# Layer 1's feed-forward moved into the rounds of its attention, row transposes in fp32, and the experts' first rows fetched one block earlier

## The chip, the cores and the metric

The kernel runs on one core of a Trainium2 chip. The metric is the device time of one execution in microseconds (us). Three runs of the kernel before gave 663.92, 665.23 and 666.76 us; the median is 665.23 us.

## The reference

The program is two gated layers over `x` of 16 batches of 256 tokens of 128 numbers. Each layer is a cross-attention to `ctx_1024` (16 x 64 rows) and a mixture of experts. What matters here is the end of layer 0 and all of layer 1:

```python
x = x + tanh(g_xattn[0]) * L0_xattn(layernorm(x), ctx)
x = x + tanh(g_ffn[0])   * L0_ffn(layernorm(x))      # shared expert + top 3 of 15 experts per token
x = x + tanh(g_xattn[1]) * L1_xattn(layernorm(x), ctx, ctx)
x = x + tanh(g_ffn[1])   * L1_ffn(layernorm(x))

# L1_xattn: 8 heads of 16, each head sees every eighth key
scores = where(mask, -1e30, Q K^T / 4); attn = softmax(scores); out = (attn V) Wo + bo

# L1_ffn: the first token of a batch chooses 2 of 8 experts for the whole batch
_, idx = top_k(x[:, 0, :] @ Wr + br, 2)
h = gelu(x W1[idx] + b1[idx]); o = h W2[idx] + b2[idx]; sum over the two / 2
```

## The kernel before

The 4096 tokens lie in SBUF as `X`, 32 tiles of 128 tokens. A **group** is four tiles (512 tokens, two batches), so there are NQ = 8 groups, numbered `n`; a batch is `b` or, in layer 1's feed-forward before, `n` too. Matmul operands of the feed-forwards are split into a high and a low fp16 half, and three matmuls replace one. The engines are ordered by semaphores alone; in each block of code each engine has its own list, and between blocks all engines meet at a barrier.

Ahead of the place that changes: the shared expert of layer 0 (`shared_hidden`, `shared_outputs`, L772 to L792, for six of the eight groups), then the 62 blocks of 256 rows of the 15 experts (L1191 to L1310). For these SP reads table words into registers (`words`), then loads each block's rows with a transposing DMA out of `sorted_rows` (L1207) into one of eight buffers cut out of `hcT`; PE computes the hidden layer (L1235 to L1237) and the outputs, ACT the gelu, DVE the split into halves, POOL the store.

The block of layer 1's attention (L1338 to L1583) begins with the last two groups of the shared expert. Then each group `n` goes through: POOL fetches the expert outputs of its tokens with 12 indirect DMAs (L1377), into one of two buffers; DVE `combine` adds them to `X` (L1413) and takes the mean and variance (L258, L262); DVE `scales` works out the norm's scale in ten small steps (L269 to L278) for the first norm of one group and the second norm of another at once; ACT normalises (L287); PE transposes (L1528), ACT copies (L1491), PE scores (L1537, L1538); DVE `less_maximum` (L1423, L1424); ACT exp (L1495); DVE `probabilities` (L1430 to L1433); PE transposes them (L1546), ACT copies (L1500), PE `attention_output` (L1553); DVE adds it (L1438) and takes the second mean and variance. For the second norm ACT normalises and rounds to fp16 (L287, L1507), DVE makes the low half (L1457), PE transposes both halves (eight fp16 transposes, L1563), ACT copies them into `uT` (L1512), and PE scores the router (L1574 to L1577); DVE `choose` picks the two experts (L1464 to L1471).

The order of the work is made by `pipelined`: at step s each engine runs its stages in a written order, each for group s minus the stage's lag. On DVE:

```python
pipelined(dve, (2, probabilities), (0, combine), (4, choose), (2, add_attention), (2, second_norm),
          (3, split_low), (1, less_maximum), (0, scales, NQ + 2))
```

So `less_maximum` of a group and its `probabilities` and `add_attention` stand in different steps, and the work of a group is spread over five steps.

Layer 1's feed-forward is a block part of its own behind it (L1586 to L1747). SP loads the two chosen experts' weights of each batch out of `ME` in SBUF (L1596, L1597, 129 KB each, six buffers). PE `hidden` (L1626 to L1628) starts when all groups' attention is done, ACT gelu (L1675), DVE both halves of the hidden layer (L1695, L1696), PE `outputs` (bias by a one-hot product L1639, then L1643 to L1645), DVE `add` (L1701), POOL stores the batch (L1609).

## Time and profile before

| | |
|---|---|
| profiled execution, its own time | 666.41 us |
| its span in the profile | 664.7 us |
| median of three runs | 665.23 us |
| busy: PE / DVE / ACT / POOL | 75% / 60% / 39% / 42% of the span |
| indirect gathers of L1377 | 449.8 to 571.5 us |
| feed-forward of layer 1 | 618 to 659 us |

The profiled execution lies 1.7 us above its own span (what is ahead of and behind the profile) and 1.2 us above the median. In the rows a line is "start, duration, engine, line, operation, out<-in, count, [idle time before it <- what ended it]". PE is TensorE's matmul, PEld its weight load, SPq the queue of SyncE, where a DMA is issued. The granted clock is in tenths of 2.4 GHz on the page (9 is all of it) and as a share elsewhere (0.50 is 1.2 GHz).

### The profile page before, as it was taken

The page shows a single profiled execution, that of the slowest core. Times are in us where ns is not written, and L with a number is a line of the kernel's source. Part 1 is how long each engine was busy: PE and PEld are TensorE (multiplying, and loading weights), DVE is VectorE, ACT ScalarE, POOL GpSimd, SP SyncE. Part 2 cuts the span into 40 slices and gives each one's busy share as a digit, 9 for nine tenths or more (in the row PEclk, how much of TensorE's full clock was granted, in tenths as well). Part 3 has the DMA queues.
Part 4 walks back from the last instruction along what each step waited for, and adds up shares of the span by engine and source line. Part 5 has one row for each costly group of instructions (what it writes and reads, how often), then busy time and mean ns, then how long its engine had stood idle before and what let it go on. Part 6 is the DMA issues. An engine that isn't in the chain of part 4 may idle for free. (4 is left out here: it accounts for less than half of the span.)

```text
span 664.7 us, 12309 instructions
## 1 busy us (share of the span) xinstructions
PE 495.7 (75%) x3066; PEld 356.0 (54%) x3066; DVE 401.1 (60%) x1367; ACT 260.7 (39%) x563; POOL 278.5 (42%) x315
## 2 busy tenths in 40 slices
PE   4808987778888887779779988969344767774895
PEld 2506665556666665224357776843233556663563
DVE  2855763135666666657546666775467677765573
ACT  0356673112233333314346665743213333344341
POOL 0153331000277667774014443437777777200033
PEclk9955555755555556579969998998655555555698
DMA  9900000000011111141047878641212123100142
GB/s 265 284 0 0 0 0 0 17 8 6 16 53 51 47 48 53 48 145 54 0 96 155 173 151 154 155 109 44 55 53 53 49 85 85 55 0 1 39 162 87
DMA packets 69498, 47.51 MB, mean 71 GB/s; under 512 B 39968, under 2 KB 63592, under 8 KB 69448
## 3 DMA queue, kind: packets, MB, share of 16 engines
q0 software_dynamic: 9952, 22.96, 12.6%
q1 hardware_dynamic: 48743, 17.40, 11.4%
q10 hardware_dynamic: 10752, 6.55, 3.7%
q8 instruction: 23, 0.38, 0.3%
q14 instruction: 28, 0.22, 0.1%
HBM read 15.92 MB, written 18.61 MB: 52 GB/s over the span
## 5 line engine op out<-in xcount | busy, mean ns | idle before, releaser
L831 POOL DMA_INDIRECT sorted_rows<-hc,pos x96 | 96.0, 1000 | 82.3 <-DVEq L947 54.9
L1377 POOL DMA_INDIRECT AT<-expert_rows,places x96 | 92.7, 966 | 32.2 <-issue 28.1
L1216 POOL DMA_DIRECT2D expert_rows<-AT x62 | 45.1, 727 | 93.5 <-ACT AT L1301 93.0
L1294 ACT ACTIVATE AT<-bank,WE 128x256 f32<-128x256 f32 x124 | 52.1, 471 | 45.6 <-PE bank L1237 43.8
L287 ACT ACTIVATE ln_out<-X,rs 128x128 f32 (+1 forms) x96 | 39.5, 482 | 47.9 <-DVE rs L278 47.9
L1271 DVE TENSOR_SCALAR hcT<-AT 128x512 f16<-128x512 f32 x62 | 26.6, 429 | 41.9 <-ACT AT L1294 38.3
L1250 PE MATMUL bank<-WE,hcT 128*128 x248 | 51.1, 224 | 0.8 <-DVE hcT L1272 0.8
L1251 PE MATMUL bank<-WE,hcT 128*128 x248 | 49.3, 225 | 0.0
L1252 PE MATMUL bank<-WE,hcT 128*128 x248 | 48.5, 222 | 0.0
L1235 PE MATMUL bank<-hcT,WE 128*128 128x256 f16 x124 | 35.5, 287 | 17.0 <-DMA hcT<-sorted_rows 16.0
L1272 DVE SCALAR_TENSOR_TENSOR hcT<-AT,hcT 128x512 f16<-128x512 f32 x62 | 42.9, 692 | 2.1
L1609 POOL DMA_DIRECT2D out<-X x16 | 11.7, 730 | 77.4 <-DVE X L1701 77.1
L1413 DVE SCALAR_TENSOR_TENSOR X<-AT,gk,X 128x128 f32<-128x128 f32 (+1 forms) x96 | 27.4, 347 | 24.3 <-DMA AT<-expert_rows,places 22.8
L1236 PE MATMUL bank<-hcT,WE 128*128 128x256 f16 x124 | 35.3, 285 | 0.0
L1237 PE MATMUL bank<-hcT,WE 128*128 128x256 f16 x124 | 35.3, 285 | 0.0
L258 DVE BATCH_NORM_STATS2 stats<-X 128x6 f32 (+1 forms) x128 | 28.0, 280 | 11.6 <-ACTq L562 5.7
L240 POOL TENSOR_TENSOR WE<-raw,WE 128x512 f32 (+1 forms) x15 | 17.4, 1160 | 31.0 <-ACT WE L236 30.3
L869 ACT COPY hcT<-bank 16x512 f32 (+1 forms) x8 | 4.6, 576 | 63.0 <-PE bank L1027 63.0
L1004 PE MATMUL bank<-Wp,xT_s 128*128 128x128 f32 x64 | 25.3, 500 | 4.9 <-DVE KmT L893 4.9
L983 PE MATMUL bank<-MT,ctx_s 64*128 64x256 f32 x32 | 16.3, 663 | 16.9 <-ACT xT_s L856 8.9
L1250 PEld LDWEIGHTS bank<-WE,hcT 128*128 128x128 f16 x248 | 24.4, 99 | 6.2 <-issue 2.1
L1495 ACT ACTIVATE AT<-AT 128x256 f32<-128x256 f32 x8 | 3.3, 416 | 61.9 <-DVE AT L1424 61.9
(300 smaller groups left out, 1355.5 us busy)
## 6 DMA issues: line engine op xcount, KB each, us to landing
expert_rows<-AT POOLq DMA_DIRECT2D x62, 128.0 KB, 2.7
hcT<-ME SPq DMA_DIRECT2D x32, 129.0 KB, 2.0
X<-in_x SPq DMA_DIRECT2D x4, 512.0 KB, 11.9
out<-X POOLq DMA_DIRECT2D x16, 128.0 KB, 2.3
sorted_rows<-zeros SPq DMA_DIRECT2D x15, 128.0 KB
sorted_rows<-hc,pos POOLq DMA_INDIRECT x96
AT<-expert_rows,places POOLq DMA_INDIRECT x96
WE<-in_L_ffn_rW ACTq DMA_DIRECT2D x1, 1024.0 KB, 14.3
```

The lines of the kernel that those rows point to most:

```text
L287: ins = nc.scalar.activation(dst[:, j, :], x[:, j, :], ACT.Identity, bias=rs[par][:, 4, second * TQ + j:second * TQ + j + 1], scale=rs[par ...
L831: nc.gpsimd.indirect_dma_start(out=sorted_rows, out_offset=bass.IndirectOffsetOnAxis(ap=pos[:, n * NK + c:n * NK + c + 1], axis=0), in_=u1 ...
L1216: pool.dma_start(expert_rows[bass.ds(b * BLK, BLK), :].rearrange("(t q) d -> q t d", q=P), ys[k]).then_inc(x_st[k], 16)
L1235: mm(o, wh, xh, start=True, stop=False)
L1236: mm(o, wh, xl, start=False, stop=False)
L1237: ins = mm(o, wl, xh, start=False, stop=True)
L1250: mm(o, hh, wh, start=(c == 0), stop=False)
L1251: mm(o, hh, wl, start=False, stop=False)
L1252: ins = mm(o, hl, wh, start=False, stop=(c == 1))
L1272: nc.vector.scalar_tensor_tensor(hs[par][:, 1, :], hf[par], SH, hs[par][:, 0, :], ALU.mult, ALU.subtract).then_inc(x_lo, 1)
L1294: ins = nc.scalar.activation(hf[par][:, s], HB[par][:, s], ACT.Gelu, bias=bias[c], scale=UN1)
L1377: nc.gpsimd.indirect_dma_start(out=Yg[n % 2][:, c, :], out_offset=None, in_=expert_rows, in_offset=bass.IndirectOffsetOnAxis(ap=places[:, ...
```

## The change

1. `EARLY` stays, but the helpers of the expert block move ahead of the block before it. SP, PE and ACT read the table words at the end of the block of the shared expert, and SP issues the first four row loads there (`FREE_EARLY = 4`), into `raw0` and `raw1`; the other four buffers stay in `hcT`.
2. The attention block and the feed-forward of layer 1 become one block, written out group by group without loops: steps s = 0 to 10, each with attention stages of groups s and s - 1 and the feed-forward of group s - 3.
3. The second norm's rows are transposed in fp32 (four transposes instead of eight), and both fp16 halves are made out of PSUM.
4. The bias of the second layer comes from `bias_rows` in DRAM by one more small DMA for each chosen expert, instead of the one-hot product.
5. The high half of the hidden layer moves from DVE to ACT (L1561 of the kernel after); one PSUM bank instead of two holds the outputs, and one the scores.

```diff
+        bias_rows = nc.dram_tensor("bias_rows", (E1, 2 * D), F16, kind="Internal").ap()
...
+        DEEP, XDEEP = 4, 8
+        FREE_EARLY = 4
+        xpT = [of[:, at:at + 512].rearrange("p (h t) -> p h t", h=2) for of, at in
+               [(r[:].bitcast(F16), at) for r in raw for at in (0, 512)] + [(hcT[:].bitcast(F16), 512 * k) for k in range(4)]]
...
                     sp.wait_ge(scat[par], 16 * NK * (NQ // 2) + 16)
+                sp.wait_ge(t_dve, T_LINKS)
+                nonlocal starts
+                starts = words(mybir.EngineType.SP, ID_WORDS, START_WORDS)
+                for b in range(FREE_EARLY):
+                    load_rows(sp, b)
...
-                sp.wait_ge(t_dve, T_LINKS)
-                starts = words(mybir.EngineType.SP, ID_WORDS, START_WORDS)
-                for b in range(BLOCKS):
+                for b in range(FREE_EARLY, BLOCKS):
                     if b >= XDEEP:
                         sp.wait_ge(x_h, done(b - XDEEP))
-                        hold(sp, "sp")
...
+            @block.sync
+            def _(sp):
+                for b in range(B):
+                    n, k = b // TPB, b % TPB
+                    after(sp, chosen, n)
+                    after(sp, m_y, b - MDEEP)
+                    for j in range(K1):
+                        e = sp.value_load(idx1[k:k + 1, n * K1 + j:n * K1 + j + 1], min_val=0, max_val=E1 - 1)
+                        sp.dma_start(wm[b % MDEEP][:, j, :], ME[:, bass.ds(e, 1), :].rearrange("p o w -> p (o w)")
+                                     ).then_inc(m_ld[b % MDEEP], 16)
+                        sp.dma_start(bm16[b % MDEEP][j:j + 1, :, :].rearrange("p h d -> p (h d)"), bias_rows[bass.ds(e, 1), :]
+                                     ).then_inc(m_ld[b % MDEEP], 16)
```

The step loops of the kernel after, shortened to the order of their calls (PE, ACT and DVE; `after(eng, signal, n)` waits until stage `signal` is done for n):

```python
for s in range(NQ + 3):   # PE
    if s >= 3: hidden(2 * (s - 3)); hidden(2 * (s - 3) + 1)
    if 2 <= s < NQ + 1: router_scores(s - 2)
    if 1 <= s < NQ + 1: transpose_probabilities(s - 1); attention_output(s - 1)
    if s >= 3: outputs(2 * (s - 3)); outputs(2 * (s - 3) + 1)
    if s == NQ + 1: router_scores(s - 2)
    if s < NQ: transpose_tokens(s); scores(s)
    if 1 <= s < NQ + 1: transpose_rows(s - 1)

for s in range(NQ + 3):   # ACT
    if 1 <= s < NQ + 1: exponentials(s - 1)
    if s >= 3:
        gelu(2 * (s - 3)); gelu(2 * (s - 3) + 1)
        hidden_high(2 * (s - 3)); hidden_high(2 * (s - 3) + 1)
    if 1 <= s < NQ + 1: stage_probabilities(s - 1)
    if s < NQ: normalise(s); stage_tokens(s)
    if 1 <= s < NQ + 1: second_normalise(s - 1); high_half(s - 1)

for s in range(3, NQ - 1):   # DVE, steps 3 to 6
    combine(s); low_half(s - 2); less_maximum(s - 1); first_norm(s); probabilities(s - 1)
    hidden_low(2 * (s - 3)); hidden_low(2 * (s - 3) + 1)
    choose(s - 2); add(2 * (s - 3))
    add_attention(s - 1); second_norm(s - 1); scales(s % 2, 0, 2)
    add(2 * (s - 3) + 1)
```

**The order on DVE.** In the kernel before, the end of a step: the row scales (L277, L278), then `probabilities` (L1430 to L1433), and the next step's `combine`.

```order
L277 SCALAR_TENSOR_TENSOR rs<-rs 128x8 [waits r1_scale_chain]
L131 REGISTER_ALU
L278 SCALAR_TENSOR_TENSOR rs<-mv,rs 128x8 [waits r1_scale_chain]
L1430 TENSOR_REDUCE Gs<-AT 128x4x8 [waits a1_exp_ready]
L131 ISA
L1431 RECIPROCAL Gs<-Gs 128x4x8 [waits a1_sum_chain]
L131 REGISTER_ALU
L1433 TENSOR_TENSOR AT<-AT,Gs 128x256 [waits a1_pT_psum,a1_sum_chain]
L1413 ISA [waits a1_gathered1]
```

In the kernel after, the middle of a step: `low_half` (L1646), `less_maximum` (L1619, L1620), the first norm (L259, L263), `probabilities` (L1625 to L1628), `hidden_low` (L1657) and the start of `choose` (L1651).

```order
L1646 SCALAR_TENSOR_TENSOR uT<-bank,uT 128x512 [waits a1_ln_chain,r1_high_ready]
L1619 TENSOR_REDUCE Gs<-bank 128x4x8 [waits a1_sc_psum]
L1620 TENSOR_TENSOR AT<-bank,Gs 128x256 [waits a1_max_chain]
L259 BN_STATS stats<-X 128x6 [waits a1_v_ready,r1_ln_ready]
L259 BN_STATS stats<-X 128x6 x3
L263 BN_AGGR mv<-stats 128x2 [waits a1_ln_chain]
L263 BN_AGGR mv<-stats 128x2 x3
L1625 TENSOR_REDUCE Gs<-AT 128x4x8 [waits a1_exp_ready,a1_ln_chain]
L1626 RECIPROCAL Gs<-Gs 128x4x8 [waits a1_sum_chain]
L1628 TENSOR_TENSOR AT<-AT,Gs 128x256 [waits a1_pT_psum,a1_sum_chain]
L1657 SCALAR_TENSOR_TENSOR WE<-WE 128x512 [waits m1_high] x2
L1651 MAX v<-bank 2x8 [waits r1_s_psum]
```

`less_maximum` stood ahead of the scales and `probabilities` behind them; now both, and the addition of the attention, stand ahead of the scales of the same step, and the low half of the router's rows ahead of both.

**The order on ACT.** In the kernel before, the middle of a step: the high half (L1507), exp (L1495), the copy of the transposed rows (L1512), with no table load.

```order
L287 ACTIVATE KmT<-X,rs 128x128
L1507 ISA [waits r1_ln_ready]
L1507 ACTIVATE hc<-KmT 128x4x128
L1495 ACTIVATE AT<-AT 128x256 [waits a1_sc_ready]
L1512 ISA [waits r1_wT_psum]
L1512 COPY uT<-bank 128x2x512
```

In the kernel after, the step's end and the next one's start: the high half (L1547), exp (L1533) and gelu (L1554) each with a table load ahead, `hidden_high` (L1561), and only then the copy of the transposed probabilities (L1538).

```order
L1547 ACTIVATE uT<-bank 128x512 [waits r1_wT_psum]
L1533 ACT_TABLE_LOAD
L1533 ACTIVATE AT<-AT 128x256 [waits a1_less_max]
L1554 ACT_TABLE_LOAD [waits m1_low]
L1554 ACTIVATE WE<-bank,hcT 128x256 [waits m1_h_psum]
L1554 ACTIVATE WE<-bank,hcT 128x256
L1554 ACTIVATE WE<-bank,hcT 128x256 [waits m1_low,m1_h_psum]
L1554 ACTIVATE WE<-bank,hcT 128x256
L1561 ACTIVATE WE<-WE 128x512 [waits m1_y_psum,m1_gelu] x2
L1538 COPY MT<-bank 64x512 [waits a1_o_psum,a1_pT_psum]
```

Gelu and the high halves of two batches now stand between exp and that copy, and the functions' tables change twice a step.

**The order on SP,** at the end of the shared expert's block. In the kernel before, the last padding DMA, the barrier, the table words, the first row load:

```order
L1091 DMA sorted_rows<-zeros 128x2x256
L796 UNCONDITIONAL_BRANCH [waits scattered1,scattered0,t_pad]
L1199 UNCONDITIONAL_BRANCH [waits barrier_Pool_Activation_PE_DVE_SP_release]
L1172 TENSOR_LOAD tab [waits t_dve]
L1207 REGISTER_ALU
L1207 ISA
L1207 DMA_TRANSPOSE hcT<-sorted_rows 128x2x256
```

In the kernel after, words and four row loads (two are shown) stand ahead of the barrier:

```order
L1128 DMA sorted_rows<-zeros 128x2x256
L734 TENSOR_LOAD tab [waits scattered1,t_dve,scattered0,t_pad]
L751 REGISTER_ALU
L751 ISA
L751 DMA_TRANSPOSE raw<-sorted_rows 128x2x256
L751 REGISTER_ALU
L751 ISA
L751 DMA_TRANSPOSE raw<-sorted_rows 128x2x256
```

## Rows read from the trace of the kernel before

**Rows 1.** The page: granted TensorE clock in 40 slices; the chain that ended last.

```profile
PEclk9955555755555556579969998998655555555698
...
POOL AT L1377 11%; DVE X L1413 2%; DMA AT<-expert_rows,places 2%; SPq L1597 1%; SPq L1596 1%; PE bank L1553 1%; PE bank L1563 1%; PE bank L1639 0%; PE bank L1643 0%; PE bank L1577 0%; ACT uT L1512 0%; PE bank L1626 0%; PE bank L1628 0%; PE 
```

**Rows 2.** Line L1377 alone: duration ns min/median/max, first and last start us.

```profile
L1377 POOL DMA_INDIRECT AT<-expert_rows,places x96: 943/947/1428, 449.8 to 570.5; - x96
```

**Rows 3.** Timeline, start us, duration us, what: the combines of groups 1 and 7.

```profile
481.54 3.49 DVE L1413 SCALAR_TENSOR_TENSOR X<-AT,gk,X 128x128 f32<-128x128 f32 x12 [7.58 <-DMA AT<-expert_rows,places]
...
574.62 2.42 DVE L1413 SCALAR_TENSOR_TENSOR X<-AT,gk,X 128x128 f32 x8 [0.15 <-DVE X L1413]
```

**Rows 4.** Timeline, 517 to 533 us, one attention round of layer 1.

```profile
517.02 0.75 DVE L1438 SCALAR_TENSOR_TENSOR X<-bank,tg,X 128x512 f32<-128x512 f32 x1
...
519.34 0.69 DVE L1457 SCALAR_TENSOR_TENSOR hc<-KmT,hc 128x512 f16<-128x512 f32 x1
...
520.75 0.16 DVE L269 TENSOR_SCALAR rs<-mv 128x8 f32<-128x8 f32 x1
520.87 0.42 ACT L1495 ACTIVATE AT<-AT 128x256 f32<-128x256 f32 x1 [7.62 <-DVE AT L1424]
...
522.83 0.61 DVE L1430 TENSOR_REDUCE Gs<-AT 128x32 f32<-128x256 f32 x1
522.95 1.66 ACT L287 ACTIVATE ln_out<-X,rs 128x128 f32 x4 [0.35 <-DVE rs L278]
...
523.95 0.43 DVE L1433 TENSOR_TENSOR AT<-AT,Gs 128x256 f32<-128x256 f32 x1
...
525.35 1.06 PE L1528 MATMUL bank<-cst,ln_out 128*128 128x128 f32 x4
525.60 0.58 ACT L1500 COPY MT<-bank 64x512 f32<-64x512 f32 x1 [0.99 <-PE bank L1546]
...
526.34 2.08 PE L1553 MATMUL bank<-VO,MT 64*128 x8
526.45 0.59 ACT L1491 COPY xT_s<-bank 128x512 f32<-128x512 f32 x1 [0.28 <-PE bank L1528]
...
528.35 0.69 PE L1537 MATMUL bank<-QK,xT_s 128*128 x2
528.70 0.63 ACT L1507 ACTIVATE hc<-KmT 128x512 f32 x1
...
532.66 0.69 PE L1538 MATMUL bank<-srow,ones 1*128 x2
```

**Rows 5.** Timeline, 618 to 652 us, the feed-forward of layer 1.

```profile
618.00 0.39 PE L1626 MATMUL bank<-uT,hcT 128*128 128x256 f16 x1
...
619.56 1.28 ACT L1675 ACT_TABLE_LOAD   x1 [4.49 <-PE bank L1628]
...
620.86 1.57 ACT L1675 ACTIVATE AT<-bank,hcT 128x256 f32<-128x256 f32 x4
...
623.24 0.39 PE L1639 MATMUL bank<-b2m,MT 8*128 8x128 f16 x2
...
625.63 0.48 DVE L1701 SCALAR_TENSOR_TENSOR X<-bank,tgs,X 128x256 f32 x1 [1.63 <-PE bank L1645]
...
626.14 25.40 SPq L1597 DMA_DIRECT2D hcT<-ME  x20
```

**Rows 6.** Timeline, DVE, its last instruction.

```profile
658.56 0.48 DVE L1701 SCALAR_TENSOR_TENSOR X<-bank,tgs,X 128x256 f32<-128x256 f32 x1 [1.08 <-PE bank L1645]
```

**Rows 7.** Windows: length, busy of PE PEld DVE ACT POOL, PEclk, DMA share, GB/s.

```profile
580.00:600.00 20.00, 15.13 (x73) 12.36 (x72) 13.21 (x58) 7.73 (x15) 0.00 (x0) 0.50 0.00 0
```

**Rows 8.** Timeline, 328 to 337 us, ahead of the first expert block.

```profile
328.64 0.75 DVE L792 SCALAR_TENSOR_TENSOR X<-bank,tgs,X 128x512 f32<-128x512 f32 x1 [1.88 <-PE bank L746]
334.17 18.29 SPq L1207 DMA_TRANSPOSE hcT<-sorted_rows  x12
337.01 0.39 PE L1235 MATMUL bank<-hcT,WE 128*128 128x256 f16 x1 [8.42 <-DMA hcT<-sorted_rows]
```

More of the change, by code:

```diff
@@ L720, in build, with words, expert_of, start_of @@
         EARLY = NQ - 2
+        DEEP, XDEEP = 4, 8
+        FREE_EARLY = 4
+        xpT = [of[:, at:at + 512].rearrange("p (h t) -> p h t", h=2) for of, at in
+               [(r[:].bitcast(F16), at) for r in raw for at in (0, 512)] + [(hcT[:].bitcast(F16), 512 * k) for k in range(4)]]
+        x_ld = [sem(f"ex_rows_loaded{i}") for i in range(XDEEP)]
+        starts = pe_ids = act_ids = None
+        def words(engine, at, count):
+            return nc.values_load_multi_w_load_instructions(
+                tab[0:1, at:at + count], engines=[engine], min_val=0, max_val=(1 << 24) - 1,
+                skip_runtime_bounds_check_because="a word holds 24 bits by its making")[1]
+        def expert_of(ids, b):
+            return nc.s_assert_within((ids[b // IDS] >> (4 * (b % IDS))) & 15, 0, E0 - 1,
+                                      skip_runtime_bounds_check_because="the table keeps an expert's number below E0")
+        def start_of(starts, b):
+            word, at = starts[b // STARTS], 8 * (b % STARTS) - 8
+            if at < 0:
+                return (word & 255) * BLK
+            return (word >> at if at else word) & (255 * BLK)
+        def load_rows(sp, b):
+            sp.dma_start_transpose(xpT[b % XDEEP], sorted_rows[bass.ds(start_of(starts, b), BLK), :]
+                                   ).then_inc(x_ld[b % XDEEP], 16)
+        def expert_slice(of, e, at, width):
+            return of[:, bass.ds(e, 1), at:at + width].rearrange("p o w -> p (o w)")
         mix = ([MT[:, QTOK * k:QTOK * (k + 1)] for k in range(2)],
@@ L1131, in _ @@
                 shared_copy(EARLY - 1, 1, act, mix)
+                nonlocal act_ids
+                act.wait_ge(t_dve, T_LINKS)
+                act_ids = words(mybir.EngineType.Activation, 0, ID_WORDS)
             @block.vector
@@ L1193, in build @@
                 "h_psum", "gelu", "split", "y_psum", "y_copied", "chain"))
-            x_ld = [sem(f"ex_rows_loaded{i}") for i in range(XDEEP)]
             x_st = [sem(f"ex_stored{i}") for i in range(DEEP)]
@@ new lines, in high_half, with gelu @@
+                def high_half(n):
+                    after(act, w_psum, n)
+                    nc.scalar.activation(uT[:, 0, n * QTOK:(n + 1) * QTOK], TU[:], ACT.Copy, scale=SU).then_inc(hi_ready, 1)
+                def gelu(b):
+                    after(act, m_h, b)
+                    after(act, m_lo, b - 2)
+                    for j in range(K1):
+                        js = slice(j * SEQ, (j + 1) * SEQ)
+                        ins = nc.scalar.activation(hf[b % 2][:, js], HB[b % 2][:, js], ACT.Gelu,
+                                                   bias=wm[b % MDEEP][:, j, 2 * D:2 * D + 1], scale=UN1)
+                    ins.then_inc(m_hf, 1)
@@ L1665, in _ @@
-            @block.scalar
-            def _(act):
-                act.sem_inc(m_hf, CREDIT)
-                def gelu(n, k):
-                    par = k % 2
-                    act.wait_ge(m_h, done(n))
-                    act.wait_ge(m_lo, free(n))
-                    for j in range(K1):
-                        js = slice(j * SEQ, (j + 1) * SEQ)
-                        ins = nc.scalar.activation(hf[par][:, js], HB[par][:, js], ACT.Gelu,
-                                                   bias=wm[k][:, j, 2 * D:2 * D + 1], scale=UN1)
-                    ins.then_inc(m_hf, 1)
-                with act.Fori(0, ROUNDS) as i:
-                    for k in range(MDEEP):
-                        gelu(i * MDEEP + k, k)
-                for n in range(ROUNDS * MDEEP, B):
-                    gelu(n, n % MDEEP)
@@ new lines, in second_norm, with scales, low_half @@
+                def second_norm(n):
+                    after(dve, x_ready, n)
+                    mean_variance(dve, ln2_link, xq(n), (n + 1) % 2, second=1)
+                def scales(par, at, norms):
+                    scales_of(dve, ln_link, par, scales_ready, at, norms)
+                def low_half(n):
+                    hi, lo = (uT[:, h, n * QTOK:(n + 1) * QTOK] for h in range(2))
+                    after(dve, hi_ready, n)
+                    nc.vector.scalar_tensor_tensor(lo, TU[:], SU, hi, ALU.mult, ALU.subtract).then_inc(lo_ready, 1)
```

570 lines of the change are left out of this document (260 added, 310 removed).

## The prediction

> **What bounds the kernel now.** I read the page first. Its chain gives 11% of the span to the gathers of L1377, the largest entry, and its clock row shows TensorE at 1.2 GHz (a 5) from slice 30 to slice 37, 481 to 615 us, which is the attention of layer 1 [rows 1]. Then the one line L1377: 96 gathers start between 449.8 and 570.5 us, so 95 distances of 1.27 us, and 12 of them, one group, are 15.2 us [rows 2]. The DVE timeline says that this paces the rounds: the combine of group 1 ends at 481.54 + 3.49 = 485.03, that of group 7 at 574.62 + 2.42 = 577.04, and 92.0 us over six rounds is 15.3 us for each; before the first of these DVE had waited 7.58 us for the gather [rows 3]. No engine has 15 us of work in such a round, and no chain of waits closes within it, since a group's stages are spread over five steps.
>
> **The round after the change.** By the order on DVE and ACT, a group now goes through nearly its whole attention between one working out of the scales and the next. I follow that ring through the rows [rows 4]; "to" means from start to start on the same engine.
>
> On DVE the scales take 2.08 (L269 at 520.75 to L1430 at 522.83). Then ACT normalises, 1.66 (L287); PE transposes, 1.06 (L1528); ACT copies, 0.59 (L1491); PE scores, 5.00 (528.35 to 532.66 + 0.69). PE's next item is `transpose_rows` of the group before: four fp32 transposes of 128x128, the shape of L1528, so 1.06. ACT makes the high half, 0.63 (L1507 is the same tile into fp16). DVE holds `low_half` and `less_maximum` one behind the other, 1.41 (519.34 to 520.75). That is 13.5 us, while DVE has only its combine (3.5) to do.
>
> From there a step with feed-forward goes on [rows 4, 5]: exp 0.42 (L1495); the gelu table, 1.28; four gelus, 1.57; two high halves, 1.26 (twice L1507's 0.63); the copy of the transposed probabilities and the attention output, 2.82 (L1500 at 525.60 to the end of L1553 at 528.42). PE then runs `outputs` of the first batch, 2.39 with its hand-over (L1639 at 623.24 to L1701 at 625.63), and DVE adds it, 0.48, before it may add the attention. Adding and the second norm take 2.32 (L1438 at 517.02 to 519.34). That is 12.5 us, the ring 26.0 us, and with some ten hand-overs between engines of about 0.05 us each 26.5 us. It is above 15.3, so the gathers are no longer waited for and the ring sets the pace.
>
> A step without feed-forward has, in place of exp to the high halves (4.53) and of `outputs` and its addition (2.87), the first norm, 1.57 (2.32 less L1438's 0.75), `probabilities`, 1.55 (522.83 to 524.38), and their transposes, about L1528's 1.06: 26.5 - 7.4 + 4.2 = 23.3 us.
>
> **The eight rounds.** Up to the combine of group 1 nothing changes (485.0). Behind it step 1 runs `less_maximum` 0.9, first norm 1.57, `probabilities` 1.55, transposes 1.06, 2.82, 2.32 and the scales 2.08, 12.5 us with hand-overs; then the combine, 3.5: group 2 ends at 501.0. Group 3: plus 23.3, 524.3. Groups 4 to 7 lie behind steps 3 to 6: plus 4 x 26.5 and 0.6 for the addition of the second batch, which now stands ahead of the combine: 630.9. That is **53.9 us later** than 577.04.
>
> **The tail.** Before, from 577.04 to the end of the last addition, 658.56 + 0.48 = 659.04, it is 82.0 us [rows 6]. After: the rest of step 7, with a second working out of scales, 24; step 8, whose first normalising is already done, 22.6; step 9: norm 1.66, transposes 1.06, two times `hidden` at 1.5 (618.00 to the table load at 619.56), gelus, high and low halves, two `outputs` and additions one after the other over one bank, 13.6; then low half, router, choice, 2.4. Now SP loads the last group's weights. One expert took 25.40 / 20 = 1.27 us before [rows 5]; the second DMA, of a bias row, is not in the trace: its issue is bounded by 0 and by those 1.27, and since a part of the 1.27 is the reading of the index, which is not repeated, I take 0.5. So 3.6 us for a batch and 1.5 to land, 5.1, and 3.6 for the second, 8.7; then `hidden`, gelus, halves, two outputs and additions, 9.2. Sum 80.5: **1.5 us less** than before. Seven of the eight groups' feed-forwards are in the rounds, but three steps of the new ring behind the last gather cost what the block of its own did. In the rounds the loads hide: the choice falls some 15 us ahead of its `hidden`, and four experts need 7.2; without that cover each step would get longer by what is above 15.
>
> **The early rows.** The shared block's last DVE work ends at 328.64 + 0.75 = 329.39, SP's first row load starts at 334.17, PE's first expert matmul at 337.01 [rows 8]. With words and four loads ahead of the barrier, at least the load's flight, 2.8 us, goes; at most the whole 7.6 us and, if SP's issue paces the block (12 in 18.29 us, 1.52 each), a little more: 3 to 10. I take 7, since SP is idle there and only the barrier and PE's words are left.
>
> **Hidden or nil.** The 62 `hold`s of SP and a shift per load: below 0.1 us each, nil to 3 us less, within the bounds above. The write of `bias_rows` lies beside layer 0, nil. The exp table load stands ahead of its wait, in ACT's idle time: low half and `less_maximum` (1.41) cover its 1.28; without them it is on the ring. The profile's table load and the gelu after it are at 619.56 + 1.28 = 620.84 and 620.86 [rows 5], so nothing lies between.
>
> The Trainium skill (ScalarE: Activation LUTs, What ACT_TABLE_LOAD costs) adds a drain of about 1.38 us to each change of tables, 2.66 us together. By it the estimate for each step with feed-forward would be some 1.4 us longer for gelu and 1.2 for exp, 15 us over six steps; this trace does not agree, with its 0.02 us, so the sum goes by the row.
>
> **Sum.** 53.9 - 1.5 - 7 = +45.4 on the profiled execution's 666.4 us: 711.8. The median lies 1.2 lower: **711 us**, 6.8% slower.
>
> **Rivals.** In all of them TensorE's share of the ring matters: 1.06 + 5.00 + 1.06 + 2.1 + 2.2 = 11.4 us at 1.2 GHz.
>
> *The clock stays at 1.2 GHz (forecast), 0.74.* At 580 to 600 us PE was busy 15.1 of 20 us and the granted clock was 0.50 [rows 7]; the new ring has about 20 of 26.5, no more, with gaps of some 4 us for the norm.
>
> *It rises for part of a step, 0.14.* The two `outputs` are over 4 us of dense fp16, and the clock did rise in such rows before (slices 38 and 39, the feed-forward, against 37 [rows 1]). If half of the steps get half of the 11.4 back as 2.4 GHz, 2.9 us on seven or eight steps: about 691.
>
> *It stays at 2.4 GHz, 0.05.* The ring is 26.5 - 5.7 = 20.8. Group 7 ends at 499.4 + 18.2 + 83.8 = 601.4; the tail loses 19 to 61.5; 601.4 + 61.5 - 659.04 = +3.9, less 7: about 662, within 0.5%. This is what the Trainium skill (TensorE: Matmul & The Clock Gate, Why this matters for your kernels) leads to, where steady activity takes the array to full speed; rows 7 speak against it.
>
> *The ring does not close and the gathers go on pacing, 0.04.* If some wait of the ring is met a step earlier than I read it, so that it comes to less than 15.2 us, group 7's combine stays at 577.0, the feed-forward of ten batches is free, and only tail and early rows count: 665.2 - 1.5 - 7 = 657, faster. Against it stands the order on DVE, where `less_maximum`, `probabilities` and the attention's addition of one group all precede the scales.
>
> *Slower still, 0.03:* hand-overs and PSUM reads above the rows', 28 a step, and 3 us from the early rows: 725.
>
> **Numbers.** The range takes in ring errors of 26.0 to 27.5 over seven steps (-4, +8), early rows of 3 to 10 (+4, -3), the bias DMA from 0 to 1.27 (-2, +3), and downward the part-clock rival: 688 to 723. It leaves out the two lowest rivals and the highest, 0.12, and the edges. A measurement of this kernel can tell about 0.5%, 3.3 us, from no change. Slower 0.91; the full clock gives same, 0.05; the open ring faster, 0.04.
>
> **What would show it.** In the profile after: distances of the combine L1607 of 23, then 26 to 27 us, with no idle time before it that a gather ended; POOL waiting for `combined` from group 4 on; DVE idle 5 to 7 us ahead of L1646; PE clock 5 from the first round to near the end; first expert matmul some 6 us earlier; combine of group 7 near 624, last addition near 704. It is wrong if combines are 15 us apart, or the clock row shows 7 or more in the rounds.

## The result, and the profile after

The changed kernel takes **696.75 us** (median of four runs, 695.47 to 698.98) against 665.85 for the kernel before, run beside it: the ratio is **1.047**, 95% interval 1.044 to 1.051. The prediction said 711 us, in a range of 688 to 723. The direction and the cause hold; the size is 14 us too high, and 6 of them lie in one term, the early rows. One run of experiment 3, in the slow state at 776.57 us where its five others took 652 to 657, is left out.

The profiled execution took 698.98 us, its span 696.1, the slowest of the four. The page of the kernel after, the clock row and the chain that ended last, to set beside [rows 1]:

```profile
PEclk9955555655555555789999999865555555555555
...
POOL AT L1396 3%; PE bank L1428 3%; PE bank L1429 2%; PE bank L1444 2%; DVE stats L259 1%; PE bank L1452 1%; ACT ln_out L289 1%; PE bank L1419 1%; PE bank L1483 1%; PE bank L1487 1%; ACT WE L1554 1%; ACT L1554 1%; DVE uT L1646 1%; DVE X L1663 1%; DVE X L1633 1%
```

The clock row has fives from slice 28 to the end, where the kernel before had its feed-forward at 6, 9 and 8 (slices 38 to 40). In the chain, the gathers fell from 11% to 3%, and lines of PE, ACT and DVE of the one attention step stand behind them: L1428 and L1429 (scores), L1444 (attention output), L1452 (row transposes), L1419, L1483, L1487.

DVE's timeline gives the paces. The combines of groups 1 and 7 [rows 3], and the last addition [rows 6] (start us, duration us, what):

```profile
468.75 3.49 DVE L1607 SCALAR_TENSOR_TENSOR X<-AT,gk,X 128x128 f32<-128x128 f32 x12 [7.44 <-DMA AT<-expert_rows,places]
...
609.87 3.48 DVE L1607 SCALAR_TENSOR_TENSOR X<-AT,gk,X 128x128 f32<-128x128 f32 x12
...
690.34 0.48 DVE L1663 SCALAR_TENSOR_TENSOR X<-bank,tgs,X 128x256 f32<-128x256 f32 x1 [2.38 <-PE bank L1489]
```

Group 1 ends at 472.24 (485.03 before, 12.8 earlier); group 7 at 613.35 (577.04 before). The starts in between are 484.32, 507.68, 533.20, 558.76 and 584.31: steps of 15.6, 23.4 and then four of 25.5 to 25.6 us, where there were 15.3. No gather is waited for after group 1. DVE now stands idle ahead of `low_half` (L1646), and POOL, ahead of the gathers of groups 6 and 7, waits for DVE's `combined`:

```profile
568.68 0.69 DVE L1646 SCALAR_TENSOR_TENSOR uT<-bank,uT 128x512 f16<-128x512 f32 x1 [6.45 <-ACT uT L1547]
...
563.08 0.94 POOL L1396 DMA_INDIRECT AT<-expert_rows,places  x1 [10.58 <-DVEq L1611]
```

From 613.35 to the end of the last addition it is 77.5 us (82.0 before).

So against the kernel before: group 1's combine -12.8, the rounds up to group 7's 141.1 - 92.0 = +49.1, the rest -4.5, together +31.8, which is 690.82 against 659.04.

The chain of waits, from 556 to 585 us, shows the ring closed: one step's longest path, in order of time (start, duration, engine and line):

```profile
558.88 1.26 ACT ln_out L289 x3
560.18 1.13 PE bank L1419 x4
...
561.97 0.69 PE bank L1428 x2
...
566.97 1.06 PE bank L1452 x4
568.06 0.60 ACT uT L1547
...
569.74 0.43 DVE AT L1620
...
570.63 1.28 ACT L1554
...
574.41 0.58 ACT MT L1538
575.03 2.07 PE bank L1444 x8
...
579.30 0.48 DVE X L1663
...
583.83 0.18 DVE rs L280
```

In the full list each piece begins where the one above it ends, but for pieces of issue (the engine waits for nothing that the profile shows) of at most 0.4 us. From the normalising after one working out of the scales (558.48; the first piece is shown from 558.88, behind 0.37 us of issue) to the next at 584.04 there is no engine that waits for anything outside this list: norm, transposes, copy, scores, row transposes (L1452), high half (L1547), low half (L1646), `less_maximum` (L1620), exp (L1533), gelu with its table (L1554), the high halves (L1561), copy (L1538), attention output (L1444), `outputs` (L1483), two additions, the second norm and the scales. That is 25.6 us.

### The profile page after: what moved, and what is told of

Read it like the earlier page. It is cut to its first block and busy times, and to the rows that moved or that the text cites. A ratio compares the mean times of both kernels' runs of the same rounds, so it can differ in the third digit from the quotient of the medians.

```text
span 696.1 us, 11486 instructions
## 1 busy us (share of the span) xinstructions
PE 502.1 (72%) x2992; PEld 354.6 (51%) x2992; DVE 389.0 (56%) x1315; ACT 270.9 (39%) x580; POOL 276.1 (40%) x315
## 5 line engine op out<-in xcount | busy, mean ns | idle before, releaser
L868 POOL DMA_INDIRECT sorted_rows<-hc,pos x96 | 94.1, 980 | 82.8 <-DVEq L984 55.4
L289 ACT ACTIVATE ln_out<-X,rs 128x128 f32<-128x128 f32 (+1 forms) x96 | 39.5, 482 | 92.8 <-DVE rs L280 92.8
L1270 PE MATMUL bank<-WE,hcT 128*128 x248 | 50.3, 221 | 0.7 <-DVE hcT L1291 0.7
L1271 PE MATMUL bank<-WE,hcT 128*128 x248 | 48.5, 222 | 0.1
L1272 PE MATMUL bank<-WE,hcT 128*128 x248 | 47.6, 219 | 0.0
L1419 PE MATMUL bank<-cst,ln_out 128*128 128x128 f32 x32 | 8.8, 431 | 37.5 <-ACT ln_out L289 37.5
L259 DVE BATCH_NORM_STATS2 stats<-X 128x6 f32<-128x128 f32 (+1 forms) x128 | 27.9, 279 | 10.4 <-ACTq L564 5.7
L1607 DVE SCALAR_TENSOR_TENSOR X<-AT,gk,X 128x128 f32<-128x128 f32 x96 | 27.3, 347 | 8.9 <-DMA AT<-expert_rows,places 8.0
L1646 DVE SCALAR_TENSOR_TENSOR uT<-bank,uT 128x512 f16<-128x512 f32 x8 | 5.5, 690 | 45.0 <-ACT uT L1547 45.0
L808 ACT ACTIVATE MT<-bank,cols 128x512 f32<-128x512 f32 x24 | 16.4, 687 | 30.3 <-PE bank L774 26.3
L612 PE MATMUL bank<-MT,xT_s 128*128 (+1 forms) x64 | 22.0, 447 | 6.0 <-ACT xT_s L579 6.0
## 6 DMA issues: line engine op xcount, KB each, us to landing
WE<-in_L_ffn_rW ACTq DMA_DIRECT2D x1, 1024.0 KB, 15.6
```

The source lines that it names most:

```text
L259: ins = nc.vector.bn_stats(stats[:, j, :], x[:, j, :])
L289: ins = nc.scalar.activation(dst[:, j, :], x[:, j, :], ACT.Identity, bias=rs[par][:, 4, second * TQ + j:second * TQ + j + 1], scale=rs[par ...
L868: nc.gpsimd.indirect_dma_start(out=sorted_rows, out_offset=bass.IndirectOffsetOnAxis(ap=pos[:, n * NK + c:n * NK + c + 1], axis=0), in_=u1 ...
L1270: mm(o, hh, wh, start=(c == 0), stop=False)
L1271: mm(o, hh, wl, start=False, stop=False)
L1272: ins = mm(o, hl, wh, start=False, stop=(c == 1))
```

## The experiments

**1. The early rows alone.** The kernel before with part 1 of the change.

```diff
+                starts = words(mybir.EngineType.SP, ID_WORDS, START_WORDS)
+                for b in range(FREE_EARLY):
+                    load_rows(sp, b)
...
-            return ((starts[b // STARTS] >> (8 * (b % STARTS))) & 255) * BLK
+            word, at = starts[b // STARTS], 8 * (b % STARTS) - 8
+            if at < 0:
+                return (word & 255) * BLK
+            return (word >> at if at else word) & (255 * BLK)
```

> The kernel before with part 1 of the change alone (helpers ahead, table words and four row loads ahead of the barrier, shorter working out of a load's address); nothing of layer 1 is touched. Theory: the changed kernel's combine of group 1 ended 12.8 us earlier than before (472.24 against 485.03), though its shared block ended 2.5 us later, and layer 1's share of that is nil; so this kernel should gain 13 to 15 us: 651 to 653 us, first expert matmul about 1 us behind the shared block's last addition (7.6 before), 62 expert blocks in about 94 us (103 before). Rival: the prediction's 7 us, then 659 us. Second rival: layer 1's new block gave part of the 12.8, then between.

Measured: **650.7 us**, ratio 0.980 (0.978 to 0.983). The gain is 13.2 us, nearly twice the 7 of the prediction and above its upper bound of 10. How long the first matmuls of PE's 62 blocks waited for their rows to land, by that line alone (us, times). In the kernel before, L1235; 8.42 of it are the wait ahead of the first block [rows 8]:

```profile
  DMA hcT<-sorted_rows: 16.0, 9
```

With the early rows alone:

```profile
  DMA hcT<-sorted_rows: 1.5, 2
  DMA raw<-sorted_rows: 0.5, 1
```

In the kernel after, L1255:

```profile
  DMA hcT<-sorted_rows: 2.3, 3
...
  DMA raw<-sorted_rows: 0.3, 1
```

**2. The shorter address alone**, no load earlier (the last five lines of the diff above, and no `hold(sp, "sp")` in the loop).

> The kernel before, with only the working out of a row load's address made shorter (two register operations for most blocks instead of three, and no hold on SP in the loop); no load is earlier. Theory: the expert block is paced by SP's issue (12 loads in 18.29 us), so this gives most of the 9 us by which the 62 blocks became shorter: 656 to 659 us. Rival: the four loads ahead give all of it, since SP then never runs short; this kernel stays within 0.5% of 665.8.

Measured: 659.7 us, ratio 0.994 (0.992 to 0.996), -4.2 us: less than the theory's 6 to 9, more than the rival's nothing. PE's waits for rows at that line:

```profile
  DMA hcT<-sorted_rows: 12.9, 7
```

SP's timeline from 305 to 360 us, in the kernel before and with the short address:

```profile
334.17 26.93 SPq L1207 DMA_TRANSPOSE hcT<-sorted_rows  x17
...
334.01 26.75 SPq L1209 DMA_TRANSPOSE hcT<-sorted_rows  x18
```

A last load is 1.19 long, so the loads start 1.61 us apart before and 1.50 here. Over all 62, from the first start to the last, it is 1.65 (334.2 to 434.9) and 1.54 (334.0 to 428.0). The edit takes away both a shift of the address and the `hold`, which raises a semaphore; no run tells the two apart. The 62 blocks are 6.6 us shorter in these two traces, of executions of 666.41 and 658.75 us; the medians show 4.2.

**3. The four loads ahead alone**, with the old address and the hold.

> The kernel with the early rows alone, with the old working out of a row load's address and the hold on SP in the loop put back: only the words and four loads ahead of the barrier are left. Measured so far: both together 13.2 us, the shorter address alone 4.2. Theory (the two add up: the four loads ahead give 6.5 us at the block's start and, with four loads in hand, fewer waits of PE inside it, the shorter address the rest): 9 us, 654 to 656 us. Rival (with four loads ahead SP never paces the block, and the shorter address gives nothing more): 650 to 652 us. Second rival (SP's issue of 1.5 us a load paces the block as before, and only the start is won): 6.5 us, 657 to 658.

Measured: 654.0 us (median of five runs), ratio 0.986 (0.984 to 0.988), by the ratio 9.4 us of 664.8. By their ratios the two parts are 9.4 and 3.9, together 13.3, and both at once give 13.1, each known to about 1.6 us: within that they add up. PE's waits for rows:

```profile
  DMA hcT<-sorted_rows: 4.2, 5
...
  DMA raw<-sorted_rows: 0.4, 1
```

PE's first matmuls waited 16.0 us for rows before, 12.9 with the short address, 4.6 with the four loads, 2.0 with both: 3.1, 11.4 and 14.0 less, beside gains of 4.2, 9.4 and 13.2. With both, a block costs PE 1.52 us from start to start ((422.6 - 329.6) / 61): SP's 1.65 is above this pace, its 1.54 about at it. The first matmul of a block waits where a load is late, and with SP no faster than PE little is caught up.

The waits inside the 62 blocks are not all of what these got shorter. The kernel before and the kernel after in the stretch of their blocks (length, busy of PE PEld DVE ACT POOL, granted clock, DMA share, GB/s):

```profile
337.00:441.00 104.00, 95.39 (x1089) 78.51 (x1090) 67.87 (x122) 67.11 (x182) 42.20 (x58) 0.95 0.73 151
...
333.00:427.00 94.00, 90.91 (x1077) 75.48 (x1078) 67.38 (x120) 66.20 (x180) 41.74 (x58) 0.98 0.77 163
```

Of the 10 us PE's idle time gave 5.5 and its busy time 4.5, for the same matmuls: the kernel before ran the first 6.4 us of its blocks at a granted clock of 0.50 (337.0 to 343.4), behind 8.42 us of waiting. What the clock is worth was not tried apart from the waits.

**4. The feed-forward behind the attention**, the rest of the changed kernel as it is.

```diff
-                    if s >= 3:
-                        hidden(2 * (s - 3))
-                        hidden(2 * (s - 3) + 1)
...
+                hidden(0)
+                for b in range(1, B):
+                    hidden(b)
+                    outputs(b - 1)
+                outputs(B - 1)
```

> The changed kernel with the feed-forward of layer 1 taken out of the steps and put behind the last one, batch after batch, everything else as it is. Theory (a ring through the whole step): the combines stay 23.4 us apart in all steps, not 15.3, so that group 7's combine ends near 472.2 + 15.6 + 5 x 23.4 = 604.8; with what stood behind that (23.4 + 21.8 for the last two steps and some 43 us for sixteen batches) the time is 695 to 705 us, and the gathers are not waited for. Rival (the feed-forward in the steps makes them long): combines 15 to 16 us apart, group 7 near 565, total about 655 to 660 us.

Measured: 703.1 us, ratio 1.059 (1.056 to 1.062). The combines of groups 6 and 7 (DVE timeline):

```profile
573.50 3.49 DVE L1604 SCALAR_TENSOR_TENSOR X<-AT,gk,X 128x128 f32<-128x128 f32 x12
...
596.29 3.49 DVE L1604 SCALAR_TENSOR_TENSOR X<-AT,gk,X 128x128 f32<-128x128 f32 x12
```

22.8 us apart without any feed-forward in the step, where the kernel before needed 15.3 for the same attention. So the feed-forward is not what made the rounds long: it adds 2.7 us to each, where alone it took 41 / 8 = 5.1 us for a group in the kernel before [rows 5, 6]. Group 7's combine ends at 599.8 and not at 604.8, half of it since group 1's already ended 2.5 us earlier (469.76), half since the steps are 22.8 and not the 23.4 expected; with the feed-forward behind it, paced in its last batches by SP's two loads for each expert, the total is as expected. The rival (15 to 16 us, 655 to 660) falls.

**5. No gelu table.**

```diff
-                        ins = nc.scalar.activation(hf[b % 2][:, js], HB[b % 2][:, js], ACT.Gelu,
+                        ins = nc.scalar.activation(hf[b % 2][:, js], HB[b % 2][:, js], ACT.Identity,
```

> The changed kernel with layer 1's gelu replaced by the identity with the same bias and scale (the function is left out), so that exp's table stays loaded and 12 table loads go. Theory from the step's rows: the load of exp's table is covered, and behind gelu's the copy of the transposed probabilities waited for ACT only 0.3 us longer than for PE (574.13 to 574.41), so each of five steps gains about 0.3 us, the steps at the end hardly more: 1 to 4 us faster than the changed kernel, 693 to 696 us. Rival: a table load costs its 1.28 us in every step: 6.4 us for gelu's alone (690). Second rival: 2.66 us for each change of tables, 12 changes, 25 to 30 us (668).

Measured: 693.6 us, ratio 1.046 (1.042 to 1.049). The total can't be told from the changed kernel's (ratio 1.047, 1.044 to 1.051), but both rivals (690 and 668) are outside the interval, 692 to 697 us. The steps are 24.9 to 25.3 us, 0.5 shorter on average. ACT's timeline in one of them:

```profile
566.23 0.42 ACT L1533 ACTIVATE AT<-AT 128x256 f32<-128x256 f32 x1 [1.55 <-DVE AT L1620]
...
569.78 0.58 ACT L1538 COPY MT<-bank 64x512 f32<-64x512 f32 x1 [0.64 <-PE bank L1437]
```

Without the load ACT is early: it waits 0.64 us for PE ahead of the copy L1538. The two table loads of 1.28 us cost 0.5 us of a step, since the one ahead of exp lies in idle time and, beside the other, DVE's `probabilities` and PE's transposes run.

**6. Exp ahead of the high half**, `less_maximum` ahead of the low half. The same work in another order on ACT and DVE, and on PE the transposes of the probabilities ahead of the router's scores (this is not in the lines below).

```diff
                     if 1 <= s < NQ + 1:
                         exponentials(s - 1)
+                    if 2 <= s < NQ + 2:
+                        high_half(s - 2)
...
-                    if 2 <= s < NQ + 1:
-                        low_half(s - 2)
                     if 1 <= s < NQ + 1:
                         less_maximum(s - 1)
...
                         probabilities(s - 1)
+                    if 2 <= s < NQ + 1:
+                        low_half(s - 2)
```

> The changed kernel, in which exp of a group stands ahead of the high half of the rows of the group before on ACT, and less_maximum, the first norm and the probabilities ahead of the low half on DVE; nothing is left out. Theory: the row transposes (1.16 us), the high half (0.62) and the low half (0.61) leave the ring, and in their place ACT becomes its longest piece: exp to 568.3 in the times of the changed kernel's step, high half 0.6, gelu's table 1.28, gelus 1.57, two high halves 1.16, so that the copy of the transposed probabilities starts near 573.0 and not at 574.4: steps with feed-forward 1.4 to 1.6 us shorter (24.0), steps without it 2.2 shorter (21.1), in all 12 to 18 us faster than the changed kernel, 679 to 685 us. Rival (no ring, each engine's own load counts): no change, within 0.5% of 697.

Measured: 680.0 us, ratio 1.022 (1.016 to 1.027), 16.7 us less than the changed kernel. The steps are 21.0 without feed-forward and 23.2, 22.8, 24.0 and 22.1 with it. ACT's timeline in the 24.0 step:

```profile
555.28 1.28 ACT L1534 ACT_TABLE_LOAD   x1
559.73 0.42 ACT L1534 ACTIVATE AT<-AT 128x256 f32<-128x256 f32 x1 [3.17 <-DVE AT L1622]
...
564.42 0.58 ACT L1539 COPY MT<-bank 64x512 f32<-64x512 f32 x1
```

The table load for exp now lies in idle time ahead of it (3.17 us of waiting follow), and the one for gelu is on the path, as expected: from exp at 559.73 to the copy at 564.42 ACT hardly waits. This step is the 24.0 of the expectation. The three others are 0.8 to 2.0 shorter still; the granted clock was 0.59 in 500 to 520, 540 to 560 and 580 to 600 us and 0.50 in 520 to 540 and 560 to 580. So the order gives about the 1.5 us that were reckoned, and what goes beyond it is probably the clock's, which the expectation had not; that part was not tried.

**7. Half of the scores' matmuls.**

```diff
-                        mm(o, xT_s[n % 2][:, j * P:(j + 1) * P], QK[:, at:at + L], start=True, stop=False)
-                        ins = mm(o, ones[0:1, :], srow[0:1, 1, at:at + L], start=False, stop=True)
+                        ins = mm(o, xT_s[n % 2][:, j * P:(j + 1) * P], QK[:, at:at + L], start=True, stop=True)
```

> The changed kernel without the bias row of layer 1's scores (half of the scores' matmuls; the bias of the query is left out). Theory: scores lie on the ring with all their 4.93 us, so every step gets 2.4 to 2.5 us shorter: combines 23.1 apart with feed-forward and 20.9 without, eight steps, 18 to 21 us faster than the changed kernel, 676 to 679 us. Rival (PE is busy 60 to 75% of a step and is not what ends it): 0 to 5 us. If the ring is right, the gain is eight times the whole 2.46 and not a part of it by PE's busy share.

Measured: 673.4 us, ratio 1.015 (1.010 to 1.019), 23.3 us less than the changed kernel, and steps of 22.3 to 22.6: 3.1 us less each, above the 2.5 of the theory. PE's timeline:

```profile
572.09 1.97 PE L1428 MATMUL bank<-QK,xT_s 128*128 128x64 f32 x8 [0.68 <-ACT xT_s L1528]
573.85 1.06 PE L1451 MATMUL bank<-cst,KmT 128*128 128x128 f32 x4
```

The eight pieces that remain start within 1.76 us (572.09 to 573.85), 0.22 each and not 0.31 (the trace shows each of these matmuls as two pieces). In the changed kernel a pair of 128-row pieces took 0.62 from its start to that of the next pair, one with a single row of weights (561.97 to 562.59); here a pair takes 0.44. With that the ring's arithmetic fits: 4.93 - 1.76 = 3.17 beside the 3.1 to 3.2 measured per step.

**8. The bias in one matmul, in PE's gap.** What the last experiment left out is put back, in one matmul of 1 row by 256 columns ahead of the transposes.

```diff
+                def scores_bias(n):
+                    after(pe, less_max_ready, n - 1)
+                    bias = srow[0:1, 1, n * 2 * L:(n + 1) * 2 * L].rearrange("p (b o l) -> p b o l", b=2, o=1)
+                    mm(S, ones[0:1, :], bias.broadcast_to([1, 2, TPB, L]), start=True, stop=False)
```

> The changed kernel with the same single bias matmul, issued ahead of the transposes, where PE stands idle 3.6 us; nothing is left out. Theory (ring): four bias matmuls, 2.5 us, leave the ring and the new one lies in the gap, so the time is that of the kernel without the bias, whose steps measured 22.4 us: 672 to 677 us. Rival: only PE's own saving of 1.6 us a step counts, 684.

Measured: 674.6 us, ratio 1.016 (1.014 to 1.018), steps of 22.3 to 22.6: all of it is won, since the new matmul lies where PE waited.

**9. The same edit where the gathers pace**, in the kernel before with the early rows.

> The kernel before with the early rows (650.7), and the single bias matmul in its attention of layer 1. Theory: its rounds are paced by the gathers, PE's saving of 1.6 us each is hidden; only the two or three rounds behind the last gather can gain, 0 to 4 us: 647 to 651 us. Rival (PE's busy time, 69% there too, is worth its share in every kernel): 8 x 1.6 = 13 us, 638.

Measured: 647.2 us, ratio 0.976 (0.974 to 0.979), beside 0.980 (0.978 to 0.983) without the edit: 3.5 us by the medians and 2.7 by the ratios, whose intervals just touch, and the rounds stay at 15.2 us (combines at 510.92, 526.22, 541.50, 556.66). The same four matmuls are worth 22 us in the ring and some 3 us, hardly clear of noise, beside a pacing queue.

**10. PE's gaps filled** with matmuls that nobody reads.

```diff
+                        fill(8, A, L)
                         transpose_probabilities(s - 1)
...
+                        fill(16, T, P)
                         transpose_tokens(s)
```

> The changed kernel with matmuls whose results nobody reads in PE's two long gaps of a step: 16 of 128x128 by 256 fp16 ahead of the transposes of the first norm and 8 ahead of those of the probabilities (3.4 and 1.7 us at 1.2 GHz, in gaps of 3.6 and 2.3). Theory of the clock rival of the prediction: the clock stayed at 0.50 because PE stands idle twice a step; with the gaps filled it rises to full speed, PE's share of the ring (about 11 us) halves, and steps are near 20 us: 655 to 665 us. Rival: the clock stays at 0.50 in spite of it, steps stay within 0.5 us of 25.55, 695 to 701 us. Between them: it rises for part of the step, 675 to 690.

Measured: 688.3 us, ratio 1.036 (1.032 to 1.041): the middle case. Steps are 23.0, 25.2, 22.7, 24.4 and 21.2 us. Two windows (length, busy of PE PEld DVE ACT POOL, granted clock, DMA share, GB/s):

```profile
560.00:563.00 3.00, 3.00 (x11) 2.41 (x11) 0.00 (x0) 0.00 (x0) 2.39 (x3) 0.50 0.15 38
...
580.00:585.00 5.00, 3.01 (x19) 2.21 (x17) 3.45 (x13) 3.54 (x9) 0.73 (x1) 1.00 0.17 56
```

In one step the clock fell to 0.50 behind the first pair of the scores (558.39), ahead of which PE had been idle 0.98 and 0.68 us, and stayed there though PE was busy all of 560 to 563; in the next step, after 1.32 and 0.67 us of idle time, it was 1.00 from 580 to 585. PE's timeline there, the first and the last of the eight pairs:

```profile
582.80 0.43 PE L1428 MATMUL bank<-QK,xT_s 128*128 128x64 f32 x2 [0.67 <-ACT xT_s L1537]
...
585.34 0.43 PE L1429 MATMUL bank<-srow,ones 1*128 1x64 f32 x2
```

At full clock the scores take 2.9 us (582.80 to 585.70) and not 4.9. These otherwise useless matmuls raised the clock for parts of the steps, 8.4 us in all, and did not hold it in every step.

**11. The ring opened.** The same stages with their own lags: the scales of step s serve the first norm of group s and the second norm of s - 2, exp and `probabilities` run one step behind `less_maximum`, the feed-forward two steps behind that.

```diff
+                in_steps((2, probabilities), (5, hidden_low, 0), (0, combine), (5, hidden_low, 1), (5, add, 0),
+                           (2, add_attention), (0, first_norm), (2, second_norm), (3, low_half), (0, both_scales),
+                           (1, less_maximum), (3, choose), (5, add, 1))
```

(This is DVE's list, each entry lag, stage and, for the feed-forward, which batch of the group; PE and ACT have such lists too.)

> The changed kernel with the same work, but the ring opened: the working out of the scales of a step serves the first norm of group s and the second norm of group s - 2 (s - 1 in the change), exp and the probabilities of a group stand one step later than its less_maximum, and the feed-forward runs two steps behind that. Theory (the order closes a ring through one step, no engine is full): combines as far apart as the gathers allow, 15 to 15.6 us, in the first steps, and near 18 us from the step in which feed-forward joins, since PE then has 1.1 + 5.0 + 1.1 + 2.1 + 1.1 + 2.9 + 4.0 = 17.2 us of work at 1.2 GHz; group 7's combine ends near 565 to 575, and with two steps to drain the kernel takes 630 to 645 us, less than the kernel before and than the kernel with the early rows alone (650.7). Rival (the merged block itself is slow: single PSUM banks, table switches, weight loads): steps stay above 22 us and the time above 670 us.

Measured: **629.7 us**, ratio **0.947** (0.944 to 0.950): 35 us faster than the kernel before, 67 faster than the changed kernel, with the same instructions but for two table loads. The combines end at 471.5, 486.6, 502.4, 516.7, 531.7, 548.3 and 564.0, 14.4 to 16.6 us apart. The page's clock row and chain, and three windows (of 500 to 628 us):

```profile
PEclk9955555565555556577998999997955555766766
...
POOL AT L1405 8%; DVE X L1587 2%; PE bank L1438 1%; PE bank L1492 1%; PE bank L1496 1%; ACT WE L1547 1%; PE bank L1437 1%; PE bank L1453 1%; DMA AT<-expert_rows,places 1%; ACT WE L1554 1%; PE bank L1498 1%; DVE stats L259 1%; PE bank L1497 1%; DVE WE L1637 1%; PE bank L1461 1%
```

```profile
520.00:540.00 20.00, 17.23 (x84) 12.74 (x83) 16.50 (x69) 10.32 (x20) 15.12 (x17) 0.50 0.29 81
540.00:560.00 20.00, 15.43 (x114) 10.87 (x112) 16.18 (x63) 13.65 (x26) 15.86 (x18) 0.84 0.32 93
...
600.00:628.00 28.00, 18.19 (x131) 10.81 (x129) 8.28 (x18) 9.89 (x21) 5.06 (x7) 0.62 0.22 72
```

The gathers (L1405 here) are again the chain's largest entry, and PE is busy 15 to 19 of 20 us from 520 on. The steps with feed-forward came out at 15 to 16.6 us and not 18. Up to 540 us the clock was 0.50 as in the changed kernel, and the combines 14.4 to 15.7 apart: the order alone brings the pace of the gathers back. Behind 540 the clock was higher too (0.84 in 540 to 560); its share of the 67 us was not tried apart.

**12. The single bias matmul on top of it.**

> The kernel with the opened ring, and the bias row of the scores added by one matmul of 1 row by 256 columns for a group in place of four of 64 columns (8 pieces of 0.31 us become 2 of at most 0.45); nothing is left out. Theory: PE's work in a step falls by about 1.6 us; the gathers pace the first six steps (combines 15.1 us apart in the kernel with the opened ring), so nothing is won there, and in the last steps, where PE is busy 18 of 20 us, at most 1.6 each: 3 to 8 us faster than that kernel's 629.7, 622 to 627 us. Rival (PE paces every step): 8 x 1.6 = 13 us, 617. Second rival: with less dense work the clock, 0.84 and 0.76 in two of its stretches, falls back to 0.50, and the time stays at 630.

Measured: 629.8 us, ratio 0.950 (0.947 to 0.952), no gain. The same windows:

```profile
540.00:560.00 20.00, 17.17 (x96) 11.62 (x94) 16.25 (x61) 13.95 (x29) 14.90 (x17) 0.59 0.37 103
...
600.00:628.00 28.00, 18.69 (x125) 11.18 (x121) 7.43 (x16) 8.06 (x18) 5.06 (x7) 0.51 0.22 72
```

PE's busy time fell by only 5.6 us over the execution (484.2 to 478.6), and the clock stood lower, 0.59 instead of 0.84 and 0.51 instead of 0.62: the second rival of the expectation. That less work caused the lower clock was not tried by itself.

## Why the prediction was right, and where it was off

*The gathers stop pacing and a ring takes their place*: right. Combines 15.6, 23.4 and 25.5 us apart (predicted 16.0, 23.3 and 26.5), no wait for a gather after group 1, POOL waiting for `combined`, DVE idle 6.4 to 6.8 us ahead of L1646 (said: 5 to 7). One detail was off: POOL waits from group 6 on and not from group 4. The experiments show the ring by four cuts: scores 3.1 us shorter make the step 3.1 us shorter (7 and 8), the same cut without the ring is worth little (9), another order shortens it, by what was reckoned in one step and by more in three (6), and opened, with all its work, it runs at 14.4 to 16.6 us (11).

*The size of the step*: 1 us too long. Scores, norms and scales fit the rows to 0.1. From the normalising to exp it took 11.7 us (558.48 to 570.20), the rows' sum of 11.4 and 0.3 of the 0.5 for hand-overs. Behind exp every term was shorter: exp to copy took 4.21 instead of 4.53, copy and attention output 2.63 instead of 2.82, `outputs` 2.26 instead of 2.39, its addition 0.40 instead of 0.48. With the 0.6 for the second batch's addition, which is off the ring, that is 4.4 us over four steps.

*The tail*: 77.5 us, predicted 80.5. The last batch took 9.2, as said. The wait for the first batch's weights came out at 5.1 as said, the second batch 3.96 later and not 3.6, so a bias row costs SP some 0.7 us and not 0.5 (1.95 from one expert's load to the next, 553.24 to 555.19, less the 1.27). The first hidden matmul of each of the last two batches, behind the choice at 672.35 (timelines of DVE and PE):

```profile
672.35 0.16 DVE L1653 CAST idx<-i 2x2 int32<-2x2 uint32 x1
...
677.63 0.39 PE L1471 MATMUL bank<-uT,hcT 128*128 128x256 f16 x1 [5.78 <-DMA WE<-bias_rows]
...
681.59 0.40 PE L1471 MATMUL bank<-uT,hcT 128*128 128x256 f16 x1 [2.50 <-DMA WE<-bias_rows]
```

The other three microseconds were steps 7 to 9 and the choice behind them, each 0.6 to 1.3 shorter.

*The early rows*: **the step that failed.** The prediction took 7 and bounded it by 3 and 10, "at most the whole 7.6 us and ... a little more". It measured 13.2. The gap ahead of the block was read rightly (7.6 us to 1.1). But the 62 blocks also went from 103 to 94 us, and the row that says so was at hand: SP's 18.29 us for 12 loads is 1.52 each by the prediction's division (1.55 from start to start), as much as PE needs for a block, so a load that comes late is never caught up. A shift and a hold per load, put down as nil to 3 us, cost 4.2 (experiment 2), and the first blocks also ran at the lower clock behind their long wait.

Of the 12.8 us between the sum of 711.8 and the profiled execution's 698.98, 5.8 are the early rows (group 1's combine at 472.24 and not at 478.0), 4.8 the rounds (4.4 of them the four steps with feed-forward) and 3.0 the tail. That makes 13.6; what lies behind the last addition was 0.8 longer than in the execution before (8.2 us against 7.4). Between these two traces the early rows show as 12.8: 6.5 in the gap ahead of the first block and 8.8 from there to group 1's combine, less 2.5 by which the shared block, the same work in both kernels, ended later (331.89 against 329.39).

*The range*: that it holds 696.75 is luck. By its own terms it ends at 711 - 4 - 3 - 2 = 702, and both the early rows (13.2 against at most 10) and the step with feed-forward (25.55 against at least 26.0) lay outside their bounds. Only the allowance for the clock rival takes it down to 688, and that rival did not come: where the clock was 0.59, the steps were as long as elsewhere. All three terms erred the same way.

*The clock at 1.2 GHz in the steps*: it holds, 0.50 in five of seven windows of 20 us from 480 to 620 and 0.59 in the two others (540 and 580). The rival of the full clock would have been worth much: at 1.00 the scores take 2.0 us less, and one step of experiment 10, with the clock between 0.61 and 1.00 in its parts, measured 21.2 (said for the full clock: 20.8). The Trainium skill (TensorE: Matmul & The Clock Gate, Why this matters for your kernels) asks for steady work of TensorE without long gaps to hold full speed. Filling the gaps did raise the clock, so the trace agrees for a part of the steps; for the rest it does not, as the clock stood at 0.50 while PE was busy 3.00 of 3.00 us, behind a stretch at 0.84 (555 to 560) in which it was idle for 1.7 us.

*The table loads*: the prediction went by 1.28 us and not by the 2.66 that the Trainium skill gives (ScalarE: Activation LUTs, What ACT_TABLE_LOAD costs). The trace bears the 1.28 out: gelu's load follows exp at once (570.20 + 0.42 = 570.62, the load at 570.63), and experiment 5, which takes both loads away, makes the step 0.5 us shorter.

## What to carry to other kernels

When an order of stages is written out, follow one group from each use of a shared step to the next: the stages that stand between two workings out of the scales are a ring, and its length is a sum of latencies that no busy share shows (PE was 72% busy, no engine was full). A lag of two steps instead of one, with the same buffers and but for two table loads the same instructions, gave 67 us. And an edit that takes work from an engine is worth its whole time on such a ring and next to nothing beside a queue that paces; price it there, not by the engine's busy time. Where two engines have the same pace, SP and PE in the expert block, a tenth of a microsecond per load, for address arithmetic and a semaphore, is not nil.

## What the runs showed of the hardware that was not expected

Fp32 matmuls of 128x64 took 0.31 us a piece when pairs of them alternated with pairs of a single row of weights, and 0.22 when they followed each other, both at a granted clock of 0.50 (experiment 7).

The granted clock fell from full speed to 0.50 at the start of such alternating fp32 pieces and stayed there while PE was never idle (558.39 to 563), with two gaps of 0.98 and 0.68 us just ahead; in the next step, with gaps of 1.32 and 0.67 us, it stayed at 1.00 through the same pieces (experiment 10). In the kernel with the opened ring PE was busy 17.23 of 20 us at 0.50 (experiment 11). And a kernel with less of PE's work had the lower clock and the same time (12 against 11).
